# A two-layer gated Flamingo block: the last eight latent keys projected once for all batches, in a tile with stacked high and low rows; one FP32 tile shared by the stages

## Chip, cores and metric

The kernel runs on one core of a Trainium2 chip. The metric is the device time of one execution in microseconds (us). Before the change three runs gave 1696.79, 1697.45 and 1690.42 us, median 1696.79.

## The reference

Eight batches, each with 100 latents of 512 values and 1444 context features of 512 values, all in FP32. Two layers follow each other, each an attention part and a second part, each added through a `tanh` gate:

```
x = x + tanh(g_xattn[0]) * L0_xattn(layernorm(x), ctx)   # 16 query heads, 4 key heads, head size 96
x = x + tanh(g_ffn[0])   * L0_ffn(layernorm(x))          # hyper connection, 50 Sinkhorn steps on 4x4
x = x + tanh(g_xattn[1]) * L1_xattn(layernorm(x), ctx)   # one head of 512, values are the features
x = x + tanh(g_ffn[1])   * L1_ffn(layernorm(x))          # silu(x Wg) * (x Wu), then Wd, 1376 wide

def L0_xattn(latents, context):
    hidden = concatenate([context, latents], axis=1)     # 1444 + 100 = 1544 keys for each batch
    q, k, v = latents @ Wq.T, hidden @ Wk.T, hidden @ Wv.T
    attn = softmax(q k / sqrt(96)); return (attn v) @ Wo.T
```

The change is about the keys and values of L0_xattn: 1544 is 12 tiles of 128 and 8 more, and these 8 are the last 8 of the batch's own 100 latents.

## The kernel before, in words

Every FP32 product is made of three matmuls in the format that TensorE takes quickly (FP32R): each operand is split into a high part, a copy rounded to FP32R, and a low part, the rest; `split_product` (L26 to L32) adds high x high (L30), low x high (L31) and high x low (L32).

**Query stage** (`project_queries`, L256). The latents are normalized and turned, and the queries of all batches projected in 24 groups (`Q_GROUPS`, 400 columns each). ScalarE copies the high half of a group out of PSUM (L397), VectorE subtracts the low half (L455), and SP stores both to DRAM (L338, L339) from a ring of four slots (`QR`). GpSimd and others prepare the key and value weights beside it. SP's list of stores ends with waits for all of them to have landed (L343), and the stage ends with it.

**Attention stage** (`attend_context`, L500), batch by batch. First the keys and values are projected in six `CHUNKS` (L62): five of 256 keys, and one of 264, made of the last context rows and the latents, whose last tile pair is 68 + 68 keys (`KEY_TILES`, L59). A chunk consists of groups: three of keys (channels on the partitions, twelve matmuls each) and one for each tile of values (twelve matmuls of 384 columns); 31 groups in all. High copies are ScalarE's (L795), low parts VectorE's (L905 for keys, L1101 for values). Between these matmuls, at the places listed in `ROUGH_AT`, TensorE computes rough scores (L1157, one matmul for each head, high parts only), and VectorE takes their maxima (`rough_maximum`, L911, L914) for the softmax's shift; a chunk of 256 keys has eight units of two heads, the chunk of 264 has sixteen of one head. After all maxima `negate` (L918) and small DMAs of SP place the negated maxima as a row of the keys.

Then 52 steps follow, 13 tiles for each of 4 key heads. In a step TensorE scores a tile (three matmuls of 400 columns), ScalarE takes the exponential (L841) and the high copy (L845), VectorE the low part (L1029), and three steps later (`LAG`) TensorE weighs the values with them (three matmuls, L1206). Row 97 of the values is ones and gives the sums, whose reciprocals go through DRAM (SP, L629, and VectorE, L939). `project_out` (L1218) follows each key head. The low parts of the chunks' features are made by GpSimd (L151). The hyper connection of the batch before (`HY_*`) runs in the gaps; in the last batch GpSimd mixes streams between its other work (`MIX_GROUPS`, `mix_op`, L740, L751 to L761). The last things of the stage are the queries of the second layer, projected for the first half of the batches and stored to a DRAM scratch `fq` (L730), and a product of 2 columns for the bias (L1299).

**Late stages** (`Late`, L1334, `attend_half`, `feed_half`). For each half of the batches: attention over the features (SP loads them, L1415, ScalarE and others round and split them, L1428 and L1435), then the feed-forward in eleven chunks (VectorE L1860 and L1864, ScalarE L1838 and L1842). The Sinkhorn steps of a half are done by VectorE (L234, L237, L241) between its other work; how many stand at each place says `SIDE_START`, `SIDE_EARLY`, `SIDE_MORE` and `SIDE_FEED` (L1329 to L1331): so many before the first features, in the first batch, and in each place of the feed-forward.

All order is written out by hand: each engine has its own list of instructions, in program order, and semaphores tie the lists together. DMAs of the large transfers are all issued by SP, which waits in its own order too.

## Time and profile before

| | |
|---|---|
| runs | 1696.79, 1697.45, 1690.42 us |
| profiled execution | 1690.17 us |
| its span, first to last instruction | 1688.4 us |
| granted TensorE clock, mean over the span | 0.974 of full |
| TensorE, matmuls | 1550.2 us busy, 92% of the span, 9112 instructions |
| TensorE, weight loads (beside the matmuls) | 1391.2 us, 82% |
| VectorE | 1163.8 us, 69% |
| ScalarE | 850.6 us, 50% |
| GpSimd | 447.5 us, 27% |
| DMA | 133.41 MB, 79 GB/s in the mean |

Read it so: the share of an engine says how much of the span it was at work, and is an average over stages that differ. Matmuls follow each other with overlapping records, so the distance of two starts is shorter than one record. What the rows below show is where TensorE stands still, at which distance its instructions start, and when the others reach the places that the change touches.

### The profile page before, as it was taken

To read this page: it belongs to the slowest core of one execution; us is meant where nothing else is said; L and a number is where in the kernel's file an instruction comes from. 1 tells how busy PE (TensorE), PEld (TensorE's weight loads), DVE (VectorE), ACT (ScalarE), POOL (GpSimd) and SP (SyncE) were. 2 spreads that over 40 slices of the span, in tenths; PEclk is the share of its full clock that TensorE was granted. 3 is DMA by queue.
4 is the path that set the end of the run, shared out by engine and by line. 5 is a ranking of instruction groups with operands and counts; after the bars stand their busy time and mean duration, and the time that the engine had idled before them with its cause. 6 is when DMAs were issued, how large, how long until landed. Compare 5 with 4: busy or idle time off the path is not lost. (4 is left out here: it accounts for less than half of the span.)

```text
span 1688.4 us, 26441 instructions
## 1 busy us (share of the span) xinstructions
PE 1550.2 (92%) x9112; PEld 1391.2 (82%) x9112; DVE 1163.8 (69%) x2820; ACT 850.6 (50%) x1744; POOL 447.5 (27%) x618
## 2 busy tenths in 40 slices
PE   6899999999999999999999999999849888889798
PEld 5799889879889979888988988987737677777597
DVE  5367578568658758887887897876479969536612
ACT  3234743844664573474385376366346522346432
POOL 3241011102102102111110210563037454347352
PEclk9989999999999999999999999999979989899999
DMA  7735121022022121111102212231374162133150
GB/s 232 216 68 159 42 51 48 21 63 58 17 51 54 34 44 50 35 43 45 53 20 61 60 32 50 71 100 33 142 238 141 56 207 84 45 105 107 56 145 20
DMA packets 123820, 133.41 MB, mean 79 GB/s; under 512 B 40562, under 2 KB 101618, under 8 KB 122370
## 3 DMA queue, kind: packets, MB, share of 16 engines
q1 hardware_dynamic: 123538, 131.68, 26.9%
q8 instruction: 73, 1.20, 0.3%
q14 instruction: 65, 0.53, 0.1%
q10 hardware_dynamic: 144, 0.00, 0.0%
HBM read 107.64 MB, written 26.00 MB: 79 GB/s over the span
## 5 line engine op out<-in xcount | busy, mean ns | idle before, releaser
L151 POOL TENSOR_TENSOR keep_c_lo<-keep_raw,keep_c_hi 128x256 fp32r<-128x256 f32 (+1 forms) x192 | 136.9, 744 | 813.6 <-ACT keep_c_hi L831 541.8
L1029 DVE TENSOR_TENSOR a_p_lo<-a_ps,a_p_hi 128x400 fp32r<-128x400 f32 (+1 forms) x416 | 235.7, 570 | 130.0 <-ACT a_p_hi L845 125.4
L914 DVE TENSOR_REDUCE a_max<-a_ps 100x2 f32<-100x512 f32 (+1 forms) x448 | 259.0, 613 | 30.4 <-PE a_ps L1157 25.2
L845 ACT ACTIVATE a_p_hi<-a_ps 128x400 fp32r<-128x400 f32 (+1 forms) x416 | 209.7, 504 | 53.8 <-PE a_ps L32 14.0
L841 ACT ACTIVATE a_ps<-a_ps 128x400 f32<-128x400 f32 (+1 forms) x416 | 203.2, 488 | 41.9 <-PE a_ps L32 41.4
L795 ACT ACTIVATE a_k_hi<-a_ps 96x256 fp32r<-96x256 f32 (+3 forms) x288 | 109.5, 380 | 166.0 <-PE a_ps L32 162.4
L1157 PE MATMUL a_ps<-a_k_hi,a_q_hi 96*100 96x256 f32 (+1 forms) x768 | 167.3, 287 | 10.6 <-DVE a_max L914 6.8
L30 PE MATMUL a_ps<-keep_c_hi,keep_wkv 128*128 128x256 f32 (+1 forms) x576 | 167.8, 291 | 9.3 <-PEq L311 9.1
L905 DVE TENSOR_TENSOR a_k_lo<-a_ps,a_k_hi 96x256 fp32r<-96x256 f32 (+3 forms) x288 | 121.5, 422 | 71.8 <-ACT a_k_hi L795 65.9
L795 ACT ACTIVATE a_v_hi<-a_ps 128x384 fp32r<-128x384 f32 (+1 forms) x104 | 51.0, 491 | 225.9 <-PE a_ps L32 225.9
L31 PE MATMUL a_ps<-keep_c_lo,keep_wkv 128*128 128x256 f32 (+1 forms) x576 | 163.2, 283 | 0.0
L32 PE MATMUL a_ps<-keep_c_hi,keep_wkv 128*128 128x256 f32 (+1 forms) x576 | 163.1, 283 | 0.0
L1435 POOL TENSOR_TENSOR t_c_lo<-t_feats,t_c_hi 128x256 fp32r<-128x256 f32 (+1 forms) x168 | 112.7, 708 | 170.1 <-DVE t_c_lo L1435 87.8
L30 PE MATMUL a_ps<-a_p_hi,a_v_hi 128*97 128x400 f32 (+1 forms) x416 | 146.3, 352 | 7.6 <-DVE a_p_lo L1029 6.9
L30 PE MATMUL a_ps<-a_q_hi,a_k_hi 97*128 97x400 f32 (+1 forms) x416 | 150.7, 362 | 0.0
L30 PE MATMUL a_ps<-keep_wkv,keep_c_hi 128*128 128x384 f32 (+1 forms) x416 | 144.4, 347 | 0.0
L31 PE MATMUL a_ps<-a_q_lo,a_k_hi 97*128 97x400 f32 (+1 forms) x416 | 143.8, 346 | 0.0
L32 PE MATMUL a_ps<-a_p_hi,a_v_lo 128*97 128x400 f32 (+1 forms) x416 | 143.5, 345 | 0.0
L32 PE MATMUL a_ps<-a_q_hi,a_k_lo 97*128 97x400 f32 (+1 forms) x416 | 143.5, 345 | 0.0
L31 PE MATMUL a_ps<-a_p_lo,a_v_hi 128*97 128x400 f32 (+1 forms) x416 | 143.3, 345 | 0.0
L31 PE MATMUL a_ps<-keep_wkv,keep_c_hi 128*128 128x384 f32 (+1 forms) x416 | 140.3, 337 | 0.0
L32 PE MATMUL a_ps<-keep_wkv,keep_c_lo 128*128 128x384 f32 (+1 forms) x416 | 140.1, 337 | 0.0
(287 smaller groups left out, 3617.1 us busy)
## 6 DMA issues: line engine op xcount, KB each, us to landing
keep_raw<-in_ctxT SPq DMA_DIRECT2D x40, 512.0 KB, 4.1
t_feats<-in_ctxT SPq DMA_DIRECT2D x16, 1024.0 KB, 6.2
t_feats<-in_ctxT SPq DMA_DIRECT2D x8, 840.0 KB, 5.9
t_feats<-in_wgT SPq DMA_DIRECT2D x20, 256.0 KB, 3.6
t_feats<-in_wuT SPq DMA_DIRECT2D x20, 256.0 KB, 4.1
t_feats<-in_wdT SPq DMA_DIRECT2D x20, 256.0 KB, 4.5
a_scale<-recip_scratch SPq DMA_DIRECT2D x32, 150.0 KB, 2.7
q_hi_scratch<-q_q_hi SPq DMA_DIRECT2D x24, 150.0 KB, 2.0
```

Source lines behind the costliest of these rows:

```text
L30: pe.matmul(out, a_hi, b_hi, start=start, stop=False)
L31: pe.matmul(out, a_hi, b_lo, start=False, stop=False)
L32: return pe.matmul(out, a_lo, b_hi, start=False, stop=stop)
L151: last = nc.gpsimd.tensor_tensor(keep["c_lo"][:, slot, k, 0:n], keep["raw"][:, k, 0:n], keep["c_hi"][:, slot, k, 0:n].bitcast(F32), ALU.su ...
L795: nc.scalar.activation(out_hi, place, ACT.Copy).then_inc(proj_hi, 1)
L841: nc.scalar.activation(bank, bank, ACT.Exp, scale=scale).then_inc(exp_done, 1)
L845: nc.scalar.activation(p_hi[0:n, g % RING, :], bank, ACT.Copy).then_inc(p_hi_ready, 1)
L905: nc.vector.tensor_tensor(out_lo, place, out_hi.bitcast(F32), ALU.subtract).then_inc(proj_lo, 1)
L914: nc.vector.tensor_reduce(maxima[:, heads[0]:heads[-1] + 1, c], ps[0:T, S0 + n % 3, 0:len(heads) * CHUNKS[c][1]].rearrange("p (h k) -> p h ...
L1029: nc.vector.tensor_tensor(p_lo[0:n, s % RING, :], ps[0:n, S0 + s % S_BANKS, 0:G * T], p_hi[0:n, s % RING, :].bitcast(F32), ALU.subtract).t ...
L1157: mm = pe.matmul(ps[0:T, S0 + n % 3, i * keys:(i + 1) * keys], q_hi[0:HD, head, :], k_hi[0:HD, kv, k0:k0 + keys], start=True, stop=True)
L1435: last = ops.tensor_tensor(self.c_lo[:, c, k, i], self.feats[:, self.slot(b), k, f0 + i.start:f0 + i.stop], self.c_hi[:, c, k, i].bitcast( ...
```

## The change

1. The keys of a batch are now 1536 (`MAIN`) in 12 tiles of 128, six equal chunks of 256, and a last tile of 72 rows, which holds the batch's last 8 latents nine times. The keys and values of these 8 latents are projected for all batches at once in the query stage, after query group 20 (`LEFT_AT`), stored to DRAM, and loaded in each batch: the keys (high and low, nine copies) with the queries, the values with `x`.
2. In the last tile the values have their high rows at 0 to 7 and 32 to 39, their low rows at 64 to 71, and zeros elsewhere; of the probabilities, rows 32 to 63 are replaced by their low part. One matmul then gives the three products that `split_product` gives. The score side is unchanged, three matmuls.
3. Rough scores: the last chunk has eight units of two heads, and one unit `ALL` of 16 matmuls of 8 columns for the last tile. In batch 0 those of chunk 0 are moved into chunk 1. The last unit stands in the last group, and `negate` for the rest after it (`MAX_REST`).
4. GpSimd's mixing in the last batch starts at groups 0, 10, 20 instead of 0, 11, 22; some parts of the hyper connection one group earlier.
5. One FP32 tile `home` serves all stages in turn (weights and `x` of the query stage, most FP32 tiles of the attention stage, queries and features of the late stages). So the second layer's queries stay in it and make no way through DRAM, and the features of the first batch are loaded by SP at the end of the attention stage. The waits for the stored queries move from the end of the query stage to the start of the attention stage.
6. In the late stage `SIDE_START` is 3 instead of 6, `SIDE_EARLY` 3 instead of 12; the remaining Sinkhorn steps come later.

```diff
-KEY_TILES = [(128 * i, 128) for i in range(11)] + [(1408, 68), (1476, 68)]
+LEFT, COPIES = 8, 9
+MAIN, LEFT_ROWS = CTX + T - LEFT, LEFT * COPIES
+NKEY = MAIN + LEFT_ROWS
+KEY_TILES = [(128 * i, 128) for i in range(12)] + [(MAIN, LEFT_ROWS)]
-CHUNKS = [(256 * c, 256, 2 * c, 2) for c in range(5)] + [(1280, 264, 10, 3)]
+CHUNKS = [(256 * c, 256, 2 * c, 2) for c in range(6)]
-MAX_FIRST, MAX_REST = GROUPS - 4, GROUPS - 2
+MAX_FIRST, MAX_REST = GROUPS - 4, GROUPS - 1
+UNITS = [PAIRS] * (NCH - 1) + [[ALL] + PAIRS]
+LAST_AT = {(1, 0): (0,), (1, 1): (1,), (1, 3): (2,), (2, 2): (3,), (3, 0): (4,), (3, 2): (5,), (4, 0): (6,), (4, 1): (7,), (4, 3): (8,)}
+START_AT = {(0, 0): ((0, 0),), (0, 1): ((0, 1),), (0, 2): ((0, 2),), (0, 3): ((0, 3),), (1, 0): ((0, 4),), (1, 1): ((0, 5),),
...
-MIX_GROUPS, MIX_STEP = (0, 11, 22), 4
+MIX_GROUPS, MIX_STEP = (0, 10, 20), 4
...  query stage, SP
+                    if i == LEFT_AT + 1:
+                        sp.wait_ge(left_lo, LEFT_PIECES)
+                        for of, to in ((vl_hi[:, :].bitcast(F32), "vl_hi"), (vl_lo[:, :].bitcast(F32), "vl_lo"),
+                                       (kl_hi.rearrange("d b h n -> d (b h n)"), "kl_hi"), (kl_lo.rearrange("d b h n -> d (b h n)"), "kl_lo")):
+                            sp.dma_start(io[to], of).then_inc(keep["left_stored"], 16)
-                for i in range(QR):
-                    sp.wait_ge(q_stored[i], Q_MOVED)
...  ScalarE
+                    if i == LEFT_AT:
+                        act.wait_ge(left_done, 1)
+                        nc.scalar.activation(vl_hi[:, :], ps[0:B * LEFT, 6, 0:KV * HD], ACT.Copy).then_inc(left_hi, 1)
+                        act.wait_ge(left_done, 2)
+                        for j in range(KV - 1):
+                            for heads_of in range(2):
+                                of, to, _ = left_keys(j, heads_of)
+                                nc.scalar.activation(to.bitcast(F32R), of, ACT.Copy).then_inc(left_hi, 1)
...  VectorE, behind it
+                                dve.wait_ge(left_hi, LEFT_PIECES)
+                                nc.vector.tensor_tensor(to.bitcast(F32R), of, hi, ALU.subtract).then_inc(left_lo, 1)
...  TensorE, after query group LEFT_AT: one value product of 384 columns and three key products of 64, each 12 matmuls
...  attention stage, SP, each batch
+                    if heads.stop == H:
+                        for k, name in ((k_hi, "kl_hi4"), (k_lo, "kl_lo4")):
+                            sp.dma_start(k[0:HD, :, MAIN:NKEY].bitcast(F32), io[name][b]).then_inc(loaded, 16)
+                    for i, name in enumerate(("vl_hi4", "vl_hi4", "vl_lo4")):
+                        sp.dma_start(v_hi[32 * i:32 * i + LEFT, NT - 1, :, 0:HD].bitcast(F32), io[name][b]).then_inc(x_loaded, 16)
...  its end
+                sp.wait_ge(wo_done, KV * B)
+                for c, (f0, n) in enumerate(SB):
+                    sp.dma_start(first_feats[:, :, f0:f0 + n], io["ctxT"][0, :, :, f0:f0 + n]).then_inc(keep["moved"][c], 16)
-                for m in range(NK):
-                    sp.wait_ge(f_copied, m + 1)
-                    sp.dma_start(io["fq"][:, m, :], f_stage[m]).then_inc(stored, 16)
...  VectorE and TensorE in a step
+                        rows, low = (slice(32, 64), p_hi) if t == NT - 1 else (slice(0, n), p_lo)
+                        nc.vector.tensor_tensor(low[rows, s % RING, :], ps[rows, S0 + s % S_BANKS, 0:G * T],
+                                                p_hi[rows, s % RING, :].bitcast(F32), ALU.subtract).then_inc(p_lo_ready, 1)
...
+                    if t == NT - 1:
+                        if kv == 0:
+                            pe.wait_ge(x_loaded, 64 * b + 64)
+                        pe.matmul(ps[0:HD + 1, o_bank(kv), 0:G * T], v_hi[0:n, t, kv, :], p_hi[0:n, g % RING, :],
+                                  start=False, stop=True).then_inc(pv_done, 1)
+                        return
...
-SIDE_START = 6
-SIDE_EARLY, SIDE_MORE, SIDE_FEED = 12, (1, 7, 8, 11), 18
+SIDE_START = 3
+SIDE_EARLY, SIDE_MORE, SIDE_FEED = 3, (1, 7, 8, 11), 18
```

## Rows read from the trace of the kernel before

**Rows 1.** Waits of TensorE: instruction, releaser: us in total, times, longest us.

```profile
PE t_ps L1569 <- DVE t_c_lo L1435: 15.8, 3, 14.5
...
PE a_ps L30 <- PEq L311: 9.1, 1, 9.1
PE a_ps L30 <- DVE a_p_lo L1029: 6.9, 3, 4.1
PE a_ps L1157 <- DVE a_max L914: 6.8, 9, 1.7
...
PE a_ps L1157 <- DMA a_q_lo<-q_lo_scratch: 2.2, 1, 2.2
```

**Rows 2.** Timeline of TensorE, batch 3: start us, us, instruction (idle before in brackets).

```profile
544.25 0.36 PE L30 MATMUL a_ps<-keep_c_hi,keep_wkv 128*128 128x256 f32 x1
...
554.75 0.28 PE L30 MATMUL a_ps<-keep_c_hi,keep_wkv 128*128 128x264 f32 x1
...
566.57 0.34 PE L30 MATMUL a_ps<-keep_wkv,keep_c_hi 128*68 128x384 f32 x1
...
568.66 0.35 PE L30 MATMUL a_ps<-a_q_hi,a_k_hi 97*128 97x400 f32 x1
...
570.67 0.35 PE L32 MATMUL a_ps<-a_q_hi,a_k_lo 97*128 97x400 f32 x1
```

**Rows 3.** Line L1299 alone: durations ns (min/median/max), first and last start us.

```profile
L1299 PE MATMUL a_ps<-keep_bk_pair,a_v_hi x16: 165/227/227, 1218.8 to 1221.1; 128*100 128x2 f32 x16
...
L1299 PE MATMUL a_ps<-keep_bk_pair,a_v_lo x16: 227/227/228, 1219.1 to 1221.4; 128*100 128x2 f32 x16
```

**Rows 4.** Groups of VectorE by form: busy us, mean ns of one, idle before.

```profile
L914 DVE TENSOR_REDUCE a_max<-a_ps 100x2 f32<-100x512 f32 x320 | 210.1, 687 | 27.1 <-PE a_ps L1157 23.5
```

**Rows 5.** Timeline of VectorE, end of the last chunk of batch 3.

```profile
565.99 1.21 DVE L914 TENSOR_REDUCE a_max<-a_ps 100x1 f32<-100x264 f32 x3 [0.22 <-PE a_ps L1157]
```

**Rows 6.** Line L397 alone, the high copies of the queries.

```profile
L397 ACT ACTIVATE q_q_hi<-q_ps x24: 484/504/506, 23.9 to 77.6; 128x400 fp32r<-128x400 f32 x24
```

**Rows 7.** Line L455 alone, the low halves of the queries.

```profile
L455 DVE TENSOR_TENSOR q_q_lo<-q_ps,q_q_hi x24: 559/574/576, 27.0 to 78.1; 128x400 fp32r<-128x400 f32 x24
```

**Rows 8.** Timeline of SP, end of the query stage and start of the next.

```profile
78.12 0.42 SPq L338 DMA_DIRECT2D q_hi_scratch<-q_q_hi  x1
...
83.34 0.45 SPq L339 DMA_DIRECT2D q_lo_scratch<-q_q_lo  x1
85.60 0.34 SPq L613 DMA_DIRECT2D a_q_hi<-q_hi_scratch  x1
```

**Rows 9.** Timeline of TensorE, chunks 0 and 2 of batch 0.

```profile
85.78 0.55 PE L30 MATMUL a_ps<-keep_c_hi,keep_wkv 128*128 128x256 f32 x1 [9.07 <-PEq L311]
...
112.35 0.28 PE L30 MATMUL a_ps<-keep_c_hi,keep_wkv 128*128 128x256 f32 x1
```

**Rows 10.** Timeline of GpSimd, last batch, split of the last chunk.

```profile
1104.78 1.46 POOL L151 TENSOR_TENSOR keep_c_lo<-keep_raw,keep_c_hi 128x264 fp32r<-128x264 f32 x2
```

**Rows 11.** Timeline of VectorE, last batch, reciprocals of key head 1.

```profile
1166.10 0.30 DVE L939 RECIPROCAL a_recip<-a_folded 16x25 f32<-16x25 f32 x1 [5.83 <-DMA a_folded<-a_scale]
```

**Rows 12.** Timeline of SP at the seam to the late stages.

```profile
1209.04 0.32 SPq L617 DMA_DIRECT2D x_scratch<-a_x  x1
...
1223.20 0.62 SPq L1415 DMA_DIRECT2D t_feats<-in_ctxT  x1
```

**Rows 13.** Timeline of ScalarE, start of the late stages.

```profile
1230.69 0.54 ACT L1443 ACTIVATE t_qs_hi<-t_queries 128x400 fp32r<-128x400 f32 x1 [6.20 <-DMA t_queries<-fq_scratch]
```

**Rows 14.** Timeline of VectorE, start of the late stages, Sinkhorn steps.

```profile
1241.30 0.26 DVE L234 TENSOR_REDUCE keep_marginal<-keep_sink 100x16 f32<-100x64 f32 x1
...
1242.14 0.22 DVE L234 TENSOR_REDUCE keep_marginal<-keep_sink 100x16 f32<-100x64 f32 x1
```

**Rows 15.** Timeline of VectorE, feed-forward of the first half, first and eleventh chunk.

```profile
1368.65 0.58 DVE L1860 TENSOR_TENSOR t_ps<-t_ps,t_p 128x400 f32<-128x400 f32 x1 [7.80 <-ACT t_p L1838]
...
1450.00 0.58 DVE L1860 TENSOR_TENSOR t_ps<-t_ps,t_p 96x400 f32<-96x400 f32 x1 [2.35 <-ACT t_p L1838]
```

More of the change, by code:

```diff
@@ L1 @@
+import math
 from contextlib import ExitStack
@@ L561, in attend_context @@
         q1 = [as_tokens(v, NK * HALF) for v in flat_v]
-        f_stage = [wo[:, m, 0:HALF] for m in range(NK)]
+        f_stage = [home[:, m * HALF:(m + 1) * HALF] for m in range(NK)]
         chunk_ready = keep["chunk_ready"]
@@ L710, in batch @@
                         load_queries(b + 1, slice(H - G, H), q_last_loaded, STEPS * (b + 1))
+                for i in range(QR):
+                    sp.wait_ge(keep["moved"][i], Q_MOVED)
+                sp.wait_ge(keep["left_stored"], 64)
                 load_queries(0, slice(0, H - G), q_loaded)
@@ L1145, in rough_scores @@
                     pe.wait_ge(rough_max, MAXIMA * b + max(n - 2, 0))
-                    if heads[0] % G == 0:
+                    if heads[0] % G == 0 and heads != ALL:
                         g = FIRST_GROUP[c] + kv
@@ L2001, in _ @@
             if half == 0:
-                t.load_features(sp, first, 0)
-                sp.dma_start(t.queries[:, :, :], io["fq"]).then_inc(t.queries_in, 16)
-                for c in range(1, NSB):
-                    t.load_features(sp, first, c)
                 def load_rows(i, part):
```

190 lines of the change are left out of this document (127 added, 63 removed).

## The prediction, made before the change was run

> **What bounds the kernel now.** I read the waits of TensorE first, then stretches of its timeline, then the engines that it waits for. The waits [rows 1] are few: 1688 us hold no wait that comes back in every batch with more than a microsecond. The large ones stand at the seams: 9.1 us between the query stage and the attention stage, 14.5 us in front of the first feature scores. In between TensorE sets the pace, so an instruction fewer on it is time. Its price is the distance of two starts, not the duration: the twelve matmuls of a value group fill 566.57 to 568.66, where the first score starts, that is 0.174 us each (duration 0.34); the first twelve of the scores start over 568.66 to 570.67, 0.183 each [rows 2]. A chunk of keys with its rough scores takes 10.50 us (544.25 to 554.75), the last one 13.91 (554.75 to 568.66). The last should take 36 key matmuls x 0.12 + 36 value x 0.174 + 16 rough x 0.12 = 12.5, so 1.4 us in it is waiting, mostly for VectorE's maxima [rows 1].
>
> **Last tile and last chunk, each of 8 batches.** Weighing the last tile takes one matmul for each of four heads instead of three: 8 x 0.183 = 1.46 us saved; each score step stays three matmuls, since 72 key rows instead of 68 change the weights and not the 400 moving columns. Bounds: 0 (another engine holds the pace of the shortened steps) to 1.46; I take 1.46: the four lie thirteen steps apart, and for the low probabilities TensorE waited only three times in 416 steps [rows 1]. Total 11.7.
> The last chunk becomes like the others, 10.50 us, plus a new unit of rough scores: 16 matmuls of 8 columns. The nearest row is the bias product, 2 columns against the same 100 weight columns [rows 3]: 16 of them, with 16 of the other half between, start over 2.6 us, 0.087 each; so 16 x 0.087 = 1.4 us (at most 0.12 each, the 256-column price: 1.9). Plus one new wait: score(0) needs all maxima, and the last pair of rough scores, which a value group of 2.1 us used to cover, now stands directly ahead of it. VectorE starts a maximum some 0.3 us after the matmul starts and takes 0.69 for 512 columns [rows 4, 5]; less what the pair itself takes, TensorE waits 0.9 to 1.0 us. Behind the wait stand all scores. Bounds 0.6 (no queue on VectorE) to 2.5 (three maxima and the previous value piece queued); I take 1.0, VectorE reached its last maximum with 0.22 us of idle before it. New chunk 10.5 + 1.4 + 1.0 = 12.9 against 13.9: 1.0 us saved, 8.0 in all. Batch 4 with its Sinkhorn start may lose a little more. The reloads of the last keys and values (five DMAs a batch on SP) are waited for some ten microseconds after they are issued: nothing; without that cover each microsecond late costs eight.
>
> The rule that speaks on the small unit: in a stream the trace gives 0.087 us a matmul. The Trainium skill (TensorE: Matmul & The Clock Gate, Back-to-back issue gap) has an isolated spacing that follows the moving columns with a floor near 25 ns, and next to it (LDWEIGHTS) a load time of the weight columns over 1.2 GHz, 83 ns for 100. By the first the unit would cost 0.4 us a batch, 8 us less in all; by the second it costs what I take. The trace sides with the second.
>
> **Query stage: what is added.** After query group 20 TensorE gets 12 + 36 matmuls: 12 x 0.174 + 36 x about 0.10 (between 0.087 and 0.12) = 5.8 us. Then ScalarE copies six pieces of 72 x 8 = 576 elements; a 400-element copy takes 0.50 [rows 6], so some 0.69 each, 4.1 us. VectorE waits for all of them before it subtracts six times (0.57 for 400 [rows 7], some 0.78 each, 4.6 us). Only then comes the low half of query group 21, for which SP waits, with everything behind it. Group 21's high copy ran near 73.4 (the last, two groups of 2.2 us later, at 77.6 [rows 6]), group 20's near 71. So 70.3 + 5.8 + 4.1 + 4.6 = 84.8, low half 85.4. SP issued group 21's stores at 78.12, one each 0.47 us [rows 8]; it is 7.2 us later, and has four more stores, 1.9 us. Against that it no longer waits for the landing (the last issue ends at 83.8, the next stage's first load is issued at 85.6 [rows 8]; of these 1.8 us some 0.4 are the start of a stage, 1.4 the landing). The attention stage starts 7.7 us later.
> It then needs less. Chunks 0 and 1 of batch 0 took 85.78 to 112.35 = 26.6 us [rows 9]. Two bare chunks are 2 x 10.5; the other 5.6 are 2.2 of waiting for queries [rows 1] and 3.4 of slow matmuls after the idle (0.55 us long at first, 0.28 at 112.35). With chunk 0's rough scores moved into chunk 1, chunk 0 has 8.5 of matmuls and about 1.9 of slow start, chunk 1 is paced by VectorE: 16 maxima x 0.61 + 6 x 0.43 + 2 x 0.55 = 13.5. Sum 23.9, 2.7 less, and the queries, issued after the landing, are covered by chunk 0. Net +5.0 us. Bounds -3 (left copies overlap the group order) to +12 (strided copies of 8 elements twice as dear).
>
> **Last batch.** GpSimd's second mixing starts a group earlier, so 8 instead of 6 of its steps stand ahead of the split of chunk 4 and all 17 ahead of that of chunk 5; the latter, at 1104.78 [rows 10], moves by 1.1 us, two short steps. TensorE waits for it already, so +1.1. But the mixing ends 2.8 us earlier, and with it the whole chain of stores and loads on SP up to the sums of key head 1, for which VectorE stood 5.83 us [rows 11]. About 3 us less of that stall, and its slow restart mostly gone, another 2: -4.0 (bounds -6 to +3).
>
> **Late stage.** The queries are no longer stored and read back, and the first batch's features are issued after the residual at 1209.04 instead of 1223.20 [rows 12]: ahead lie about 4 MB of stores, and 14 us should do for 2.9 MB. ScalarE's 6.20 us wait before the queries goes [rows 13], all behind it moves up 6.2: high copy, splits, first scores. What is late next is VectorE: its Sinkhorn steps before the first natural-feature piece shrink from 36 to 12; three of them take 0.84 us [rows 14], 0.28 each, 0.3 with the gaps: 6.2 + 24 x 0.3 = 13.4 us to that piece. But those 24 steps are not gone. They are done in the feed-forward, where 21 of them a chunk already make VectorE the slowest: ten chunks over 81.35 us [rows 15]. 24 more at 0.28 are 6.7, at the chunk's whole rate 24/21 x 8.1 = 9.3; I take 7.2. Net -6.2, bounds -13 (feed-forward had slack) to +1 (features not in).
>
> **Sum.** +5.0 - 8.0 - 11.7 - 4.0 - 6.2 = -24.9 us on the profiled execution's 1690.2: 1665.3. That execution is the lowest of what was measured; the median of the runs shown is 1696.8, two of three lie 7 above it. I predict 1668 for the median.
>
> **Rivals.** (1) The gain is mostly swallowed: VectorE is behind in the last group (2.5 us at each score(0), +12) and the strided copies cost their upper bound (+7): 1687. For it: three maxima in one group; against: VectorE idles there now. (2) A larger gain: small products at the rule's 25 ns, or the query-stage copies hidden: 8 less each, 1657. For the latter: only order, not load, puts them on SP's path. (3) Slower: the first score waits for its row of maxima. Each batch, the four DMAs that place it leave after the first negate, now about 6.7 us ahead of score(0) instead of 7.4; issues of 0.65 and a landing near 2 need 4.7, so 2 us are spare. If the new reloads delay them, each microsecond beyond costs 8; from 3.1 us of wait the gain is gone, at 4.5 the time is 1704. For it: SP is the busiest queue; against: it idles before those DMAs. (4) The features loaded ahead do not arrive in time, or the new order ends the stage later: +6, 1674; inside the forecast's range.
>
> **Chances.** Forecast with (4), 1655 to 1682: 0.63. Swallowed (1): 0.17. Larger (2): 0.13. Slower (3): 0.07. Range 1650 to 1688: the cases' ends, leaving out half of (2) and (3) and a little of (1). A change under 0.5% (8.5 us) can't be told from none here; below 1688.3 is faster: 0.63 + 0.13 + half of (1) = 0.85; same 0.09; slower 0.06.
>
> **What would show it.** In the profile after: last chunk near 12.9 us from its first key matmul to score(0), with a wait of 1 us for a maximum each batch; 416 - 64 + 32 weigh matmuls with three-product spacing 0.183; attention starts near 93.5 and chunk 2 of batch 0 near 117.5; the stall near step 36 of the last batch under 2 us; ScalarE's wait for queries gone, ten feed-forward chunks near 88.5 us. Wrong if attention starts before 88 or after 98, if the maximum's wait is over 2 us, or if feed-forward keeps 81 us.

## The result, and the profile after

The changed kernel takes 1679.18 us (median of four runs, 1678.03 to 1679.69) against 1696.25 for the kernel before (median of four, 1690.42 to 1697.45). The ratio is 0.9905, 95% interval 0.9885 to 0.9925: faster by about 1%, where 1668 was forecast. The profiled execution of the changed kernel took 1678.78 us with a span of 1677.0 at a mean granted clock of 0.969, against 1690.17, 1688.4 and 0.974 before. On the two profiled executions the gain is 11.4 us, where the sum of the prediction was 24.9; on the medians it is 17.1, where 28.8 was forecast. The profiled execution of the kernel before is the fastest of its four runs.

The kernel before scatters more than the changed one, between 1687.5 and 1699.0 us over all its runs, so times of different experiments are compared here by their ratio to runs of the kernel before that were taken with them, and causes are read from the traces.

The waits of TensorE in the changed kernel (us in total, times, longest us), which answer to [rows 1]:

```profile
PE a_ps L31 <- PEq L347: 14.2, 1, 14.2
...
PE t_ps L1679 <- DVE t_c_lo L1545: 9.2, 1, 9.2
...
PE a_ps L31 <- issue: 6.9, 7, 1.9
...
PE a_ps L31 <- DVE a_p_lo L1133: 4.7, 4, 2.3
...
PE a_ps L1261 <- ACT a_k_hi L893: 2.8, 1, 2.8
```

The seam between the query stage and the attention stage grew from 9.1 to 14.2 us. The wait for the first features (L1679) fell from 14.5 to 9.2. The nine waits for maxima inside the last chunks are gone; in their place stand eight at score(0), one in each batch: seven of 6.9 us in all that the profile puts down to "issue", and one of 0.83 that it puts down to VectorE's maximum (L1017). In batch 3 the last maximum ends at 570.71 and score(0) starts at 570.81, so the seven are read here as waits for it too.

Split at the same marks in both traces, the difference after minus before is (the last column takes for "before" the second profile, before_again, described under the experiments):

| stretch | predicted | measured | against before_again |
|---|---|---|---|
| up to chunk 2 of batch 0 | +5.0 | +9.6 | +9.3 |
| last chunks of the eight batches | -8.0 | -8.0 | -9.5 |
| all other work of batches 0 to 6 from there | -10.2 | -4.5 | -6.3 |
| last batch without its last chunk, up to the bias product | -5.5 | -0.7 | -2.4 |
| from the bias product to the end | -6.2 | -7.8 | -11.2 |
| sum | -24.9 | -11.4 | -20.2 |

Only the first row is the same within half a microsecond; the others carry a scatter of 1.5 to 3.4 us from the choice of one execution.

(In the prediction's parts the 11.7 of the weigh matmuls is 1.46 for each batch: 10.2 stand in the third row, 1.5 with the last batch's 4.0 in the fourth.)

### The profile page after: what moved, and what is told of

It is laid out like the page before. It is cut to its first block and busy times, and to the rows that moved or that the text cites. A ratio compares the mean times of both kernels' runs of the same rounds, so it can differ in the third digit from the quotient of the medians.

```text
span 1677.0 us, 26480 instructions
## 1 busy us (share of the span) xinstructions
PE 1546.4 (92%) x9128; PEld 1398.4 (83%) x9128; DVE 1162.3 (69%) x2766; ACT 850.4 (51%) x1745; POOL 447.6 (27%) x618
## 5 line engine op out<-in xcount | busy, mean ns | idle before, releaser
L169 POOL TENSOR_TENSOR keep_c_lo<-keep_home,keep_c_hi 128x256 fp32r<-128x256 f32 x192 | 137.5, 746 | 800.0 <-ACT keep_c_hi L929 534.2
L1133 DVE TENSOR_TENSOR a_p_lo<-a_ps,a_p_hi 128x400 fp32r<-128x400 f32 x384 | 219.1, 571 | 122.3 <-ACT a_p_hi L943 118.6
L1017 DVE TENSOR_REDUCE keep_home<-a_ps 100x2 f32<-100x512 f32 x392 | 254.0, 679 | 31.5 <-PE a_ps L1261 27.1
L31 PE MATMUL a_ps<-keep_c_hi,keep_wkv 128*128 128x256 f32 x576 | 168.6, 293 | 14.2 <-PEq L347 14.2
L1261 PE MATMUL a_ps<-a_k_hi,keep_q_ring_hi 96*100 96x256 f32 (+1 forms) x896 | 168.0, 276 | 3.5 <-ACT a_k_hi L893 2.8
L32 PE MATMUL a_ps<-keep_c_lo,keep_wkv 128*128 128x256 f32 x576 | 164.3, 285 | 0.0
L33 PE MATMUL a_ps<-keep_c_hi,keep_wkv 128*128 128x256 f32 x576 | 163.9, 285 | 0.0
L31 PE MATMUL a_ps<-keep_q_ring_hi,a_k_hi 97*128 97x400 f32 (+1 forms) x416 | 152.2, 366 | 7.7 <-issue 6.9
L33 PE MATMUL a_ps<-keep_q_ring_hi,a_k_lo 97*128 97x400 f32 (+1 forms) x416 | 144.5, 347 | 0.0
L32 PE MATMUL a_ps<-keep_q_ring_lo,a_k_hi 97*128 97x400 f32 (+1 forms) x416 | 144.4, 347 | 0.0
L31 PE MATMUL a_ps<-a_p_hi,a_v_hi 128*97 128x400 f32 x384 | 134.9, 351 | 5.5 <-DVE a_p_lo L1133 4.7
```

The costliest lines, as they stand in the source:

```text
L31: pe.matmul(out, a_hi, b_hi, start=start, stop=False)
L32: pe.matmul(out, a_hi, b_lo, start=False, stop=False)
L33: return pe.matmul(out, a_lo, b_hi, start=False, stop=stop)
L169: last = nc.gpsimd.tensor_tensor(keep["c_lo"][:, slot, k, 0:n], keep["raw"][:, k, 0:n], keep["c_hi"][:, slot, k, 0:n].bitcast(F32), ALU.su ...
L1017: nc.vector.tensor_reduce(maxima[:, heads[0]:heads[-1] + 1, at], ps[0:T, S0 + n % 3, 0:len(heads) * keys].rearrange("p (h k) -> p h k", h= ...
L1133: nc.vector.tensor_tensor(low[rows, s % RING, :], ps[rows, S0 + s % S_BANKS, 0:G * T], p_hi[rows, s % RING, :].bitcast(F32), ALU.subtract) ...
```

## What the traces show without an experiment

**The last chunk, as forecast.** Timeline of TensorE, batch 3 of the changed kernel, which answers to [rows 2] and [rows 3]:

```profile
557.95 0.28 PE L31 MATMUL a_ps<-keep_c_hi,keep_wkv 128*128 128x256 f32 x1
...
559.75 1.49 PE L1261 MATMUL a_ps<-a_k_hi,keep_q_ring_hi 96*100 96x8 f32 x16
561.10 0.36 PE L31 MATMUL a_ps<-keep_c_hi,keep_wkv 128*128 128x256 f32 x1
...
569.59 0.40 PE L1261 MATMUL a_ps<-a_k_hi,keep_q_ring_hi 96*100 96x256 f32 x2
570.81 0.42 PE L31 MATMUL a_ps<-keep_q_ring_hi,a_k_hi 97*128 97x400 f32 x1 [0.83 <-issue]
```

The last chunk takes 570.81 - 557.95 = 12.86 us, forecast 12.9. The sixteen matmuls of 8 columns fill 559.75 to 561.10, 1.35 us, forecast 1.4. The wait ahead of score(0) is 0.83, forecast 0.9 to 1.0. That the eight batches sum to just the forecast 8.0 is partly luck: they gained 0.62, 1.02, 1.05, 1.05, 1.77, 0.89, 0.89 and 0.73, and batch 4's 15.70 us before the change were 17.23 in before_again.

**Batch 4: a longer wait, and behind it a low clock.** There VectorE starts its Sinkhorn work inside the last group, and score(0) waits 1.89 us instead of 0.83. The timeline of TensorE behind that wait, and two windows of the same trace (length, busy time and instructions of PE, its loads, DVE, ACT, POOL; PEclk; DMA share; GB/s):

```profile
706.57 0.42 PE L31 MATMUL a_ps<-keep_q_ring_hi,a_k_hi 97*128 97x400 f32 x1 [1.89 <-issue]
...
707.05 0.54 PE L33 MATMUL a_ps<-keep_q_ring_hi,a_k_lo 97*128 97x400 f32 x1
707.39 0.54 PE L31 MATMUL a_ps<-keep_q_ring_hi,a_k_hi 97*128 97x400 f32 x1
```

```profile
699.00:704.60 5.60, 5.60 (x37) 5.37 (x35) 5.23 (x16) 1.59 (x5) 0.00 (x0) 1.00 0.00 0
707.00:710.00 3.00, 3.00 (x10) 2.96 (x10) 1.88 (x6) 2.31 (x5) 0.00 (x0) 0.50 0.01 1
```

The granted clock is 0.50, that is 1.2 GHz, for the 3 us behind the wait, and matmuls start 0.34 us apart instead of 0.18. Steps 0 to 3 of this batch are 1.3 us longer than before the change. In the seven batches in which TensorE waited 0.83 us steps 0 to 3 took 3.13 us, so no low clock stood there. But the longer wait does not settle it either. In left_last, described below, TensorE waits the same 1.89 us at the same place, and the clock stays at full, 2.4 GHz:

```profile
708.37 0.42 PE L31 MATMUL a_ps<-keep_q_ring_hi,a_k_hi 97*128 97x400 f32 x1 [1.89 <-issue]
```

```profile
708.80:711.80 3.00, 2.92 (x16) 2.54 (x16) 2.12 (x7) 2.52 (x6) 0.00 (x0) 1.00 0.01 1
```

So it was in four of the twelve kernels with the new last chunk (left_last, left_scalar, left_no_copies, mix_late: waits of 1.89 to 1.90, steps 0 to 3 in 3.13); in the other eight the steps took 4.2 to 5.1 us behind waits of 1.64 to 1.92. What decides it was not found.

**Batch 5: a small round trip.** The reciprocals of a key head go to DRAM and come back. SP, then VectorE, then TensorE, around step 27 of batch 5:

```profile
865.78 0.35 SPq L719 DMA_DIRECT2D recip_scratch<-a_recip  x1
869.14 0.31 SPq L721 DMA_DIRECT2D keep_home<-recip_scratch  x1
...
871.79 0.47 DVE L1049 TENSOR_TENSOR keep_home<-a_ps,keep_home 96x300 f32<-96x300 f32 x1 [2.50 <-DMA keep_home<-recip_scratch]
...
874.11 0.61 PE L31 MATMUL a_ps<-a_p_hi,a_v_hi 128*97 128x400 f32 x1 [2.29 <-DVE a_p_lo L1133]
```

SP may load them only when the store has landed. That took 3.36 us here; in most heads it is 1.3. Step 27 became 3.85 us longer than before the change. The kernel before has such late landings too, at step 40 of batches 1 and 6 (3.2 and 3.1 us), where the changed kernel has none. Over batches 0 to 6 the steps 27 and 40 cost 1.4 us more than before; behind the last step of a batch, where the same round trip is made for the last key head, 1.0 us less.

**Last batch.** Timeline of ScalarE, then of TensorE, in chunk 4 of the last batch:

```profile
1096.51 1.06 ACT L929 ACTIVATE keep_c_hi<-keep_home 128x1024 fp32r<-128x1024 f32 x1 [4.78 <-DMA keep_home<-latT_scratch]
...
1097.98 0.45 PE L1261 MATMUL a_ps<-a_k_hi,keep_q_ring_hi 96*100 96x256 f32 x2 [2.81 <-ACT a_k_hi L893]
```

GpSimd's split of chunk 4 frees the raw buffer into which SP loads chunk 5. More mixing steps ahead of it make this load late; ScalarE stands 4.78 us in its own order for the load (3.44 before), and TensorE 2.81 us for the key copies behind it (1.54 before). Then the granted clock was low, 0.58 in the mean from 1099 to 1102:

```profile
1099.00:1102.00 3.00, 3.00 (x18) 3.00 (x17) 2.27 (x5) 1.16 (x4) 2.84 (x3) 0.58 0.24 68
```

Chunk 4 took 15.05 us against 12.60. Against that, the stall for the sums of key head 1 is 3.26 us instead of the 5.83 of [rows 11].

**Late stage.** TensorE's first feature score, and its first natural-feature piece:

```profile
1227.22 0.75 PE L1679 MATMUL t_ps<-t_c_hi,t_qs_hi 128*100 128x512 f32 x1 [9.15 <-DVE t_c_lo L1545]
...
1240.68 0.33 PE L1701 MATMUL t_ps<-keep_ident,keep_home 128*128 128x128 f32 x1 [2.07 <-DVE t_n_lo L1645]
```

At the second mark the kernel before stood at 1257.00, after a wait of 8.34 us: the changed kernel is 16.3 us ahead, of which 3.6 it had at the bias product. So up to here the late stage gained 12.7 us, forecast 13.4. The feed-forward, with VectorE's first and eleventh chunk as in [rows 15]:

```profile
1354.07 0.58 DVE L1970 TENSOR_TENSOR t_ps<-t_ps,t_p 128x400 f32<-128x400 f32 x1 [8.18 <-ACT t_p L1948]
...
1436.28 0.57 DVE L1970 TENSOR_TENSOR t_ps<-t_ps,t_p 96x400 f32<-96x400 f32 x1
```

takes 82.21 us against 81.35, not the 88.5 of the prediction. The lead is 14.6 us when it begins, 13.7 at its eleventh chunk, 11.5 when TensorE has passed a wait of 4.25 us for the last low part. So 4.8 us were given back, forecast 7.2.

## Experiments

**The kernel before once more.** No edit.

> The kernel before, profiled once more; nothing is changed. Its first profile is an execution of 1690.2 us, the other three executions took 1695.7 to 1697.5. Theory A (small waits for the round trip of the reciprocals through DRAM, which moved by up to 2 us between heads of one execution): this profile lands at 1696 +- 1.5, and the extra 6 us are 2 to 4 waits of 1 to 4 us at score steps 27 and 40 of some batches and nowhere else. Theory B (one place, a seam): one stretch, at the start of the attention stage or of the late stage, is longer by about 6 us and all batches take the same time as in the first profile.

It took 1699.0 us with a span of 1697.2, 8.8 more than in its first profile. The start of the attention stage is 0.8 us earlier, batch 4's last chunk takes 17.2 instead of 15.7, step 40 of batch 6 takes 6.74 instead of 5.14, the end of the last batch is 1.8 longer, and the stretch from the bias product to the end of the span 3.4 longer (473.0 against 469.6; from the first half's norm transposes to TensorE's last matmul it is 4.2). Neither theory holds: the scatter sits in several places behind waits, four tenths of it in the late stages. What follows for the comparison: a single stretch of two profiles differs by 3 to 4 us in the late stages without any edit, and batch 4's last chunk by 1.5, while chunks 0 to 4 of batches 1 to 6 agree within 0.02 and the other last chunks within 0.04.

**The stores of the left keys last.**

```diff
-                    if i == LEFT_AT + 1:
+                    if i == NQ - 1:
                         sp.wait_ge(left_lo, LEFT_PIECES)
```

> The changed kernel with one edit: SP issues the four stores of the left keys and values after the stores of all query groups and no longer behind group 21's. Main theory: the three issues of query stores of 1.6 to 2.0 us each that follow the two stores of keys are held because the queue behind SP is full; with the big stores last nothing is behind them, the attention stage starts 4 us earlier (93.6 instead of 97.6) and the time falls by 4: 1675. Rival: the 1.6 to 2.0 us are the price of these stores wherever they stand (the queue works them off before the next load): SP's list is shorter but the loads of keys and queries in the attention stage are late by the same, and the time falls by less than 1 us: 1678.5.

In the changed kernel, SP's queue around these stores reads:

```profile
84.69 0.32 SPq L374 DMA_DIRECT2D q_hi_scratch<-keep_q_ring_hi  x1
...
88.36 0.43 SPq L380 DMA_DIRECT2D kl_lo_scratch<-keep_home  x1
88.84 1.61 SPq L374 DMA_DIRECT2D q_hi_scratch<-keep_q_ring_hi  x1
90.49 2.04 SPq L375 DMA_DIRECT2D q_hi_scratch<-keep_q_ring_hi  x1
92.58 1.95 SPq L374 DMA_DIRECT2D q_lo_scratch<-keep_q_ring_lo  x1
```

The first row is group 21's first store: the prediction had it at 85.3, so the chain of copies and subtractions was right. Three issues take 1.6 to 2.0 us instead of 0.43 to 0.47 [rows 8]. Chunk 2 of batch 0 comes at

```profile
121.94 0.28 PE L31 MATMUL a_ps<-keep_c_hi,keep_wkv 128*128 128x256 f32 x1
```

With the stores last, TensorE and SP of left_last show:

```profile
94.37 0.55 PE L31 MATMUL a_ps<-keep_c_hi,keep_wkv 128*128 128x256 f32 x1 [9.83 <-PEq L347]
...
107.32 0.61 PE L1261 MATMUL a_ps<-a_k_hi,keep_q_ring_hi 96*100 96x256 f32 x2 [2.63 <-DMA keep_q_ring_lo<-q_lo_scratch]
...
122.18 0.28 PE L31 MATMUL a_ps<-keep_c_hi,keep_wkv 128*128 128x256 f32 x1
```

```profile
100.94 0.34 SPq L698 DMA_DIRECT2D keep_q_ring_hi<-q_hi_scratch  x1
```

The stage starts 3.3 us earlier, and nothing is won: the query loads leave only at 100.94, when the stores have landed, TensorE waits for them, and chunk 2 comes at 122.18, in the changed kernel at 121.94. The time is 1680.1 (ratio 0.9925, 0.9899 to 0.9951). The rival was right.

**The left work spread over six groups.** Products after group 16, one copy and one subtraction after each of the next groups (each key product in a bank of its own), stores last.

```diff
+                    if LEFT_AT < i < LEFT_AT + LEFT_PIECES:
+                        of, to, _ = left_keys(*divmod(i - LEFT_AT - 1, 2))
+                        nc.scalar.activation(to.bitcast(F32R), of, ACT.Copy).then_inc(left_hi, 1)
```

> The changed kernel with the left keys' work spread: products after query group 16, then one copy of ScalarE and one subtraction of VectorE after each of the next six groups (the three key products in three PSUM banks), the four stores last. Main theory: the 8.9 us in which ScalarE's six copies and VectorE's six subtractions held up group 21's low half are what made SP idle for 5.8 us; spread, SP never idles, the attention stage starts near 88.5 (83.8 in the kernel before, 2 of four more issues, 2 to 3 of TensorE's 5.8 us), 9 us earlier than in the changed kernel, time 1670. Rival: TensorE's 5.8 us set the end whatever the order (groups follow each other every 2.2 us and SP needs 1.9): start near 92, time 1674.

The stage starts at 89.36, as the main theory has it, and SP does not idle. But again the query loads leave late, at 95.87, TensorE waits 2.0 us for them, and chunk 2 comes at 117.1, 4.8 us earlier than in the changed kernel instead of 9. SP, then TensorE:

```profile
95.87 0.34 SPq L696 DMA_DIRECT2D keep_q_ring_hi<-q_hi_scratch  x1
```

```profile
117.11 0.28 PE L31 MATMUL a_ps<-keep_c_hi,keep_wkv 128*128 128x256 f32 x1
```

Time 1674.2, ratio 0.9888 (0.9858 to 0.9918).

**Query loads ahead of the wait.**

```diff
-                sp.wait_ge(keep["left_stored"], 64)
                 load_queries(0, slice(0, H - G), q_loaded)
...
+                        if isinstance(b, int) and b == 0:
+                            sp.wait_ge(keep["left_stored"], 64)
```

> left_spread with one more edit: in the attention stage SP waits for the landing of the left keys only ahead of their own loads, and not ahead of batch 0's query loads. In left_spread the stage started at 89.36, but the query loads left SP at 95.87, and TensorE stood 2.0 us for them and ran part of chunk 1 at a low granted clock; chunks 0 and 1 took 27.7 us against 24.3 in the changed kernel. Theory A (the landing of the large stores gates the queries, through one wait in SP's order): query loads leave at 90.5, no wait for queries, chunks 0 and 1 in 24.3 again, chunk 2 at 113.7 instead of 117.1, time 1670.8. Rival B (the transfers themselves share the queue and the queries arrive behind the stores whatever is waited for): loads leave at 90.5, but the wait for q stays near 2 us and chunk 2 comes at 116.5 to 117.

Theory A fell. SP's query loads are now issued directly behind the stores and are held:

```profile
92.06 1.02 SPq L696 DMA_DIRECT2D keep_q_ring_hi<-q_hi_scratch  x1
93.14 3.38 SPq L696 DMA_DIRECT2D keep_q_ring_lo<-q_lo_scratch  x1
96.57 3.37 SPq L696 DMA_DIRECT2D keep_q_ring_hi<-q_hi_scratch  x1
```

The DMA share is 0.96 to 1.01 from 92 to 100 us. Chunk 2 comes at 120.2, 3 us later even than rival B had it and than in left_spread; the ratio is 0.9907 (0.9887 to 0.9927). The wait was not what cost the time: without it the issues themselves are held while the stores are under way.

**Left products after group 12, stores issued by ScalarE after group 19.**

```diff
+                    if i == LEFT_AT + LEFT_PIECES:
+                        act.wait_ge(left_lo, LEFT_PIECES)
...
+                            act.dma_start(io[to], of).then_inc(keep["left_stored"], 16)
```

> As left_spread, but the left products come after query group 12 (pieces after groups 13 to 18) and the four stores of the left keys and values are issued by ScalarE after group 19 instead of by SP at the end. In left_spread and spread_loads the stores of 1.77 MB stood at the end of SP's list; the DMA share went to 0.98 for 88 to 92 us, against 0.69 in the middle of the query stage, and the next loads left late (95.9) or were held in SP for 3.4 us each. Theory A (the transfer of the nine copies at the seam is what is paid: about 6 us at 288 GB/s, and it has room in the middle of the stage at a share of 0.7): attention starts near 87, batch 0's queries are loaded at 87.5, chunks 0 and 1 take 24.3, chunk 2 comes at 111.5 against 121.9 in the changed kernel and 117.1 in left_spread; time 1669. Rival B (the queue stores themselves need the whole rate, so what is put into the middle only pushes them out): chunk 2 at 116 to 118, 1674.

The traffic moved, and so did the place where it is paid. SP of left_scalar, in the middle of the query stores:

```profile
79.94 2.16 SPq L374 DMA_DIRECT2D q_lo_scratch<-keep_q_ring_lo  x1
82.14 2.05 SPq L375 DMA_DIRECT2D q_lo_scratch<-keep_q_ring_lo  x1
84.24 1.76 SPq L374 DMA_DIRECT2D q_hi_scratch<-keep_q_ring_hi  x1
```

Five of SP's own issues, from 75.9 to 86.0, took 0.9 to 2.2 us while ScalarE's stores, issued from 76.1 on from another queue, were under way, where 0.43 to 0.47 is usual. The attention stage starts at 94.1, chunk 2 comes at 118.9; ratio 0.9921 (0.9902 to 0.9941). Rival B's result.

**No stores of the left keys at all.** The reloads keep their size and take their rows from the stored left values, so the last eight keys of each batch, and with them the output, are other numbers.

```diff
-                                       (kl_hi.rearrange("d b h n -> d (b h n)"), "kl_hi"), (kl_lo.rearrange("d b h n -> d (b h n)"), "kl_lo")):
...
-                            sp.dma_start(k[0:HD, :, MAIN:NKEY].bitcast(F32), io[name][b]).then_inc(loaded, 16)
+                            sp.dma_start(k[0:HD, :, MAIN:NKEY].bitcast(F32), io[name][b, :].partition_broadcast(HD).rearrange(
+                                'p (h n) -> p h n', n=LEFT_ROWS)).then_inc(loaded, 16)
```

> left_spread, but the two stores of the left keys (864 KB each, nine copies) are left out, and each batch's reload of the same size takes its rows from the stored left values instead, so the keys of the last eight latents, and with them the output, are other numbers. All engines' work and the reloads stay. Three places of the stores (behind group 21, last on SP, from ScalarE after group 19) gave chunk 2 of batch 0 at 121.9, 117.1 to 122.2 and 118.9, against 112.4 before the change. Theory A (the transfer of the 1.77 MB is what is paid, wherever it stands): without it SP ends 1 us earlier, the next stage's query loads leave at 88.5 instead of 95.9, nothing waits for them, chunk 2 comes at 111 to 112.5 instead of 117.1, time 1669. Rival B (the 400-column query stores are themselves behind, through TensorE's 5.8 us of left products): chunk 2 at 115 to 117, 1673.

```profile
86.93 0.55 PE L31 MATMUL a_ps<-keep_c_hi,keep_wkv 128*128 128x256 f32 x1 [5.25 <-PEq L347]
...
110.92 0.28 PE L31 MATMUL a_ps<-keep_c_hi,keep_wkv 128*128 128x256 f32 x1
```

The query loads leave at 87.79, nothing waits for them, and chunk 2 comes at 110.92: 6.2 us earlier than in left_spread, from which only the two stores are missing, 11.0 earlier than in the changed kernel, and 1.4 earlier than before the change. Ratio 0.9870 (0.9848 to 0.9893); left_spread's 0.9888 isn't told apart from it, so this stands on the trace. Theory A: what is paid at this seam is the nine copies of high and low keys, 1.77 MB. Of the 6.2 us the two issues were 1.1, some 5 are the transfer. In none of the five kernels that store the copies was it hidden: their chunk 2 comes 6.2 (left_spread), 8.0 (left_scalar), 9.2 (spread_loads), 11.0 (the changed kernel) and 11.3 us (left_last) later than here, the last two with ScalarE's and VectorE's hold-up of group 21 besides. No run leaves the stores out of the changed kernel's own order.

**Mixing at the old places** (the third start is 21, where it was 22 before the change).

```diff
-MIX_GROUPS, MIX_STEP = (0, 10, 20), 4
+MIX_GROUPS, MIX_STEP = (0, 11, 21), 4
```

> The changed kernel with MIX_GROUPS (0, 11, 21) instead of (0, 10, 20): GpSimd's mixing of the last batch starts at the old places. In the changed kernel chunk 4 of the last batch took 15.05 us against 12.60 before: the split of chunk 4 ended 1.4 us later against the chunk's start, so the load of chunk 5 into the same buffer was late, ScalarE stood in order behind it, TensorE waited 2.8 us instead of 1.5 and then ran for some 4 us at a granted clock of 0.58 to 0.85. Main theory: with the old places the wait is again 1.5 us and the clock stays, chunk 4 takes 12.6; but the mixing ends later and the stall of VectorE for the sums of key head 1 grows from 2.5 back to 5 us, so the time moves by -2.4 + 2.5 = 0 (1679 +- 1). Rival: the early start was worth nothing at the later stall (it is behind another DMA): time falls by 2.4 to 1677.

```profile
1094.54 1.06 ACT L929 ACTIVATE keep_c_hi<-keep_home 128x1024 fp32r<-128x1024 f32 x1 [3.51 <-DMA keep_home<-latT_scratch]
```

ScalarE's wait is 3.51 us, TensorE's 1.54, chunks 0 to 4 of the last batch take 60.81 instead of 63.17. The stall for the sums of key head 1 is 6.06 us again, and from the last score(0) to the bias product it takes 99.1 instead of 94.5. Time 1680.4, ratio 0.9930 (0.9907 to 0.9953), not told apart from the changed kernel's 0.9905. The main theory holds in its mechanism: in this pair of profiles the early start takes 4.6 us from the end and puts 2.4 us in chunks 0 to 4. The size is less sure: in the other kernels with the early start and one weigh matmul the end took 93.9 to 96.8 us, against 99.1 here.

**The last pair of rough scores earlier.**

```diff
-(2, 2): (3,), (3, 0): (4,), (3, 2): (5,), (4, 0): (6,), (4, 1): (7,), (4, 3): (8,)}
+(2, 1): (3,), (2, 3): (4,), (3, 1): (5,), (3, 2): (6,), (4, 0): (7,), (4, 2): (8,)}
```

> The changed kernel with the rough scores of the last chunk placed earlier: units 3 to 8 at (2,1) (2,3) (3,1) (3,2) (4,0) (4,2), so one value product of three matmuls stands between the last pair and score(0). In the changed kernel TensorE stands 0.83 us there in seven of eight batches and the last chunk takes 12.86. Theory A: VectorE needs 0.3 + 0.69 us after the last pair, 0.52 of it is now covered, wait 0.3, last chunk 12.35, eight times 0.5 = -4 us. Rival B: VectorE is behind in the last group (its value piece and two maxima queue there), so the maximum ends at the same time and the wait only moves: 12.8, time as in the changed kernel.

```profile
165.02 0.42 PE L31 MATMUL a_ps<-keep_q_ring_hi,a_k_hi 97*128 97x400 f32 x1 [0.30 <-DVE keep_home L1017]
```

The wait is 0.30, as theory A has it; the last chunk takes 12.35 us in four batches, 12.52 in three and 13.93 as before in batch 4: -3.1 us in all, 4 were expected. The ratio, 0.9914 (0.9897 to 0.9930), does not show it.

**Rows of the split features 1056 bytes apart again.**

```diff
-keep_sb(early, n, [128, 2, NK, CHUNK_MAX], F32R)
+keep_sb(early, n, [128, 2, NK, CHUNK_MAX + 8], F32R)
```

> The changed kernel with the two tiles of the split features 8 columns wider in the row (264 as before the change, of which 256 are used); no instruction changes. In the changed kernel a chunk with pairs takes 10.53 us against 10.44 before, and key matmuls start 0.1202 us apart against 0.1181. Theory A: rows that begin 1024 bytes apart slow the reading a little; with 1056 bytes the chunk is back at 10.44, about 3 us over all batches. Rival B: the spacing comes from something else (the order, the place of the other tiles) and stays 10.53.

Chunk 3 of batch 3, in the changed kernel and then in this one:

```profile
524.46 0.28 PE L31 MATMUL a_ps<-keep_c_hi,keep_wkv 128*128 128x256 f32 x1
...
534.98 0.28 PE L31 MATMUL a_ps<-keep_c_hi,keep_wkv 128*128 128x256 f32 x1
```

```profile
525.75 0.28 PE L31 MATMUL a_ps<-keep_c_hi,keep_wkv 128*128 128x256 f32 x1
...
536.19 0.28 PE L31 MATMUL a_ps<-keep_c_hi,keep_wkv 128*128 128x256 f32 x1
```

10.52 and 10.44 us. It was profiled once, so it has no interval. Chunks 0 to 4 take 58.38 to 58.46 us in batches 1 to 6, against 58.69 to 58.72 in the changed kernel; this stretch repeats within 0.05 in nearly every other kernel, so 0.3 us a batch is no scatter. With the last chunk's 0.04 it is 2.7 us in all. Theory A. The wider tiles also moved what lies behind them in memory by 256 and 512 bytes, which this run does not separate; for the stride speaks that the kernel before, laid out otherwise with 1056-byte rows, has 10.44 as well. Why the reading is slower was not shown.

**Three weighs of the last tile.** The product is added three times, so the output weights the last eight keys wrongly.

> The changed kernel, but the last tile's weigh matmul is issued three times (its product is added three times, so the weights of the last eight keys are wrong in the output); everything else stays. It gives the price of the two matmuls that the stacked tile saves. Theory A: 32 x 2 x 0.183 = +11.7 us on TensorE: steps 15, 28 and 41 are 0.36 us longer, as in the kernel before (0.73 to 1.09), and so is the first chunk of each next batch. Rival B: part of it was hidden, +4 to +8 only.

From score(0) of batch 0 to the first chunk of batch 1, in the changed kernel and then in this one:

```profile
166.38 0.42 PE L31 MATMUL a_ps<-keep_q_ring_hi,a_k_hi 97*128 97x400 f32 x1 [0.83 <-DVE keep_home L1017]
...
229.00 0.68 PE L31 MATMUL a_ps<-keep_c_hi,keep_wkv 128*128 128x256 f32 x1
```

```profile
166.00 0.42 PE L31 MATMUL a_ps<-keep_q_ring_hi,a_k_hi 97*128 97x400 f32 x1 [0.83 <-DVE keep_home L1017]
...
229.79 0.68 PE L31 MATMUL a_ps<-keep_c_hi,keep_wkv 128*128 128x256 f32 x1
```

The 64 added matmuls make batch 0's scores 1.17 us and the first five chunks of batches 1 to 6 0.37 us longer: 1.54 a batch, 12.3 over eight, expected 11.7. Steps 15, 28 and 41 are 0.35 to 0.39 us longer in every batch. The span grew by 14.1; the rest is other waits that came and went in batches 4 to 7. Nothing of this saving was hidden.

**Sinkhorn steps at the old places.**

```diff
-SIDE_START = 3
-SIDE_EARLY, SIDE_MORE, SIDE_FEED = 3, (1, 7, 8, 11), 18
+SIDE_START = 6
+SIDE_EARLY, SIDE_MORE, SIDE_FEED = 12, (1, 7, 8, 11), 18
```

> The changed kernel with SIDE_START 6 and SIDE_EARLY 12 as before the change: 36 Sinkhorn steps instead of 12 ahead of the first natural-feature piece. By the prediction's step these 24 steps cost 24 x 0.3 = 7.2 us there, and what they cost in the feed-forward was put at 7.2. Theory A (what the traces showed: the first half's attention ended 3.3 us closer to its start than that, the feed-forward gave back 3.1 to 3.5 only): from the first feature score to the first norm transpose 76.4 us as before (68.9 in the changed kernel), from there to the end 3 us less (373 instead of 376), net +4 to +5. Rival B (fully given back): 76.4 and 369: net 0.

TensorE's wait for the first natural-feature piece is back at its 8.34 us:

```profile
1251.35 1.11 PE L1701 MATMUL t_ps<-keep_ident,keep_home 128*128 128x128 f32 x4 [8.34 <-DVE t_n_lo L1645]
```

From the first feature score to the first norm transpose it takes 77.2 us (68.9), from there to TensorE's last matmul 371.5 (376.1): 3.7 us more in the two together. From the bias product to the end of the span it is 5.1 more (466.9 against 461.8). Theory A. That is beyond the scatter: in the eleven kernels with the new places this stretch took 458.7 to 463.5 us. The feed-forward took 81.40 us, as before the change.

**The gains together.** left_scalar, chunk_stride and last_pair_earlier in one kernel.

> left_scalar's edits, the wider rows of chunk_stride and the earlier pairs of last_pair_earlier together in the changed kernel. If the three gains add, as they lie in different places: -8 to -10 (seam of the stages) - 2.7 (0.3 us for each batch's chunks) - 3 (last chunk 12.35 to 12.5 instead of 12.86): 1664 to 1666, against 1679.2 for the changed kernel. Rival: the waits for the reciprocals' round trip and the clock after VectorE's Sinkhorn start in batch 4 fall elsewhere and take 3 to 5 us of it: 1669.

1670.7 us (1667.8 to 1675.9), ratio 0.9866 (0.9846 to 0.9887), the lowest ratio here of a kernel that leaves nothing out; the changed kernel has 0.9905 (0.9885 to 0.9925), whose interval this one just touches. Both forecasts, 1664 to 1666 and 1669, were too low. Chunks 0 to 4 take 58.4, the last chunk 12.3 to 12.5 (13.9 in batch 4), and chunk 2 of batch 0 comes at 118.3 us. The last two gains were there in full, the first only with 3.6 us (3.0 in left_scalar).

## Why the prediction was right in sign and half right in size

**Faster, and why.** Three of the parts that it named carry the gain: the stacked tile (12.3 us by three_weighs, forecast 11.7), the even last chunk (8.0 for 8.0, a sum with luck in it), the late stage (7.8 for 6.2, by another part than it said, see below). The weigh matmuls are 1184 where they were 1248, 64 fewer (the prediction's "416 - 64 + 32" is a slip in writing, its price is of the 64). The unit of sixteen small matmuls took 1.35 us, 0.084 each, as the row of the bias product had it. The Trainium skill (TensorE: Matmul & The Clock Gate, LDWEIGHTS) gives column counts over 1.2 GHz for loading weights, 83 ns for 100 columns. The trace agrees with that section, and not with the floor of 25 ns that the one on the back-to-back issue gap gives for isolated matmuls.

**The step that failed first: the query stage.** "It has four more stores, 1.9 us." The four issues did take 2.2 us. But the term priced a store by its issue alone, and two of these carry 864 KB each. The 0.47 us [rows 8] were of stores with 150 and 50 KB. Their transfer was the term left out. In the changed kernel it shows in the three issues held behind them, 5.7 us from 88.84 to 94.57 where 1.4 was priced: 4.3 of the seam's miss of 4.6 (+9.6 instead of +5.0). In left_spread's order the two stores cost 6.2 us, 1.1 of it issue, by left_no_copies. The part's other steps stood: group 21's store at 84.69 for 85.3, copies of 0.65 us for 0.69, subtractions of 0.76 for 0.78, and 2.3 us less in chunks 0 and 1 for 2.7.

**The batches: -4.5 instead of -10.2.** The saving of 1.46 a batch was in the trace. Against it stood what the prediction had not priced, 5.7 us: 2.1 for rows that lie 1024 bytes apart (chunk_stride: 0.3 a batch), 1.3 for the low clock behind batch 4's wait ("may lose a little more" named the place and gave no price), 0.4 in the first four steps of the other six batches, 1.4 for late landings of the reciprocals at steps 27 and 40, of which 1.0 came back behind the last steps, and 1.5 that is spread over many steps and stays unassigned. Against before_again the row is -6.3.

**The last batch: -0.7 instead of -5.5.** "TensorE waits for it already, so +1.1" followed only the split of chunk 5. The split of chunk 4 moved too, and it frees the buffer for chunk 5's load, in front of which ScalarE stands in order: +2.3 us. And the end, from the last score(0) to the bias product, gained 3.0 where some 6 were put (3 of the stall, 2 of its slow restart, 1.1 of weigh matmuls): the stall shrank by 2.6 of 5.8, to 3.26 and not under the 2 of the prediction.

**The late stage: -7.8 for -6.2, near in sum and not in its parts.** The gain ahead of the feed-forward came as worked out (12.7 for 13.4). But the prediction let the 24 moved Sinkhorn steps give back all that they gained, and put the whole 6.2 on the queries and features. By sinkhorn_back the moved steps are worth 5.1 of the 7.8, and 2.7 are left for queries and features, although the first feature score did come 5.3 us sooner behind the bias product. The feed-forward was priced as if VectorE's rate set every chunk; ten of them took 0.9 us more, not 7.2. The given-back time sat in the rest of the attention (1.7), there (0.9) and at the last chunk (2.2). By the prediction's own sign, "if feed-forward keeps 81 us", this step was wrong: it took 82.2, with 88.5 forecast. Its other two signs came close without being met: the attention stage started at 97.6 with 98 as the limit, and the longest wait for a maximum was 1.89 with 2.

Of the rivals, (4) with 1674 and the swallowed gain (1) with 1687 lie nearest to the 1679.2, and neither happened. For (1), the wait at score(0) was 0.83 (1.89 in batch 4) and not 2.5, and the strided copies were not at their upper bound; it was the stores behind them. Rivals (2), (3) and (4) did not happen: no score waited for its row of maxima, and the features were in.

Three things stay open. What makes the clock fall behind batch 4's wait in eight kernels and not in four was not found. Why the landing of a 1.6 KB store takes 3 us at some heads and 1.3 at most others was not found; the places repeat from run to run (step 40 of batch 1 took 4.60 us in both profiles of the kernel before, step 27 of batch 5 took 5.3 to 7.5 us in the changed kernel and in all its variants but three_weighs, where step 40 of that batch took 5.0 instead, and 3.4 to 3.6 before the change). And the scatter of the late stages between two executions of one kernel (3.4 us in before_again) has no cause here.

## What to carry to other kernels

A store has two prices, its issue and its transfer; at this seam the second was paid by whatever DMA came next, other stores or the next stage's loads, and neither another place nor another queue for the issue hid it. Nine copies were stored here where one holds the data; a reload that makes the copies was not tried. When an engine's work is put earlier, follow every buffer that it frees, not only the consumer of its result, and look for who stands in order behind the reload. And profile the kernel before twice: the stretches that differ between the two are those in which a small gain can't be read.

## What the runs showed of the hardware that was not expected

- The row stride of the split features mattered a little: with rows 1024 bytes apart a chunk of some 76 matmuls took 10.52 us, with 1056 bytes 10.44.
- A wait of 0.83 us ahead of a dense stretch cost hardly more than itself, seven times; one of 1.89 us was followed by 3 us at a granted clock of 0.50 in the changed kernel, which cost 1.3 us more, and by no low clock in left_last.
- While 1.77 MB of stores from ScalarE's queue were under way, five of SP's own issues of small stores took 0.9 to 2.2 us instead of 0.47.
